# Clearing a stage's semaphores at the head of the next stage, on GpSimd

## The chip, the cores and the metric

One core of one Trainium2 chip runs the whole program. The metric is the device time of one execution in microseconds (us), the median over the timed runs. Lower is better.

## The reference

The input x is 128 x 64 x 256 (batch, node, feature), the adjacency is 64 x 64. Four layers follow one another, and each ends in `x = layernorm(x + layer(x))`:

```python
x = _layernorm(x + _L0_gnn_ref(...))   # spectral filter: eigenvectors U of the graph Laplacian,
                                       # U @ (relu(U.T x W1 + b1) W2 + b2)
x = _layernorm(x + _L1_gnn_ref(...))   # A_hat x, two products with batch norm after each, relu
x = _layernorm(x + _L2_gnn_ref(...))   # graph attention, 4 heads, softmax over 512 edges
x = _layernorm(x + _L3_gnn_ref(...))   # two mixing products with relu, then LSTMs over windows
                                       # of 1, 2, 3 and 4 nodes
```

The change touches none of this arithmetic. It concerns only how the stages of the program are joined.

## The kernel before, in words

The program is written engine by engine, with semaphores set and waited for by hand. It is made of seven stages in a fixed order, each a Python function: `spectral_basis` (the eigenvectors, small serial steps), `spectral_filter`, `batch_normed`, `graph_attention`, `two_products`, `skip_lstms` and `add_and_store` (the final residual, norm and store). The 128 x 64 rows are 64 tiles of 128 rows, worked in 16 groups of 4 tiles in most stages.

A stage is one `nc.Block()`. Inside a block each engine (TensorE, VectorE, ScalarE, GpSimd, SyncE) has its own body of instructions. At the block's end stands a barrier of all engines: every engine but GpSimd drains and adds one to a semaphore, GpSimd waits for all of them and then releases them with a second semaphore. In the trace these instructions carry the line of the block's `with` statement: L202 for `spectral_basis`, L1176 for `spectral_filter`, L1313 for `batch_normed`, L1622 for `graph_attention`, L996 for `two_products`, L2202 for `skip_lstms`, L2387 for `add_and_store`. Nothing of a stage starts before the barrier of the stage ahead of it is passed, on any engine.

Each stage draws its own semaphores from `scope` (L99). When the stage is done they must stand at zero before another stage may take the same numbers, since every stage counts from zero. Before the change, `sem.clear()` (L110 to L115) does it, as the last statement of each stage: it opens a further block, in which only GpSimd has a body, one `sem_clear` for each semaphore of the stage (L115), and every engine passes that block's own barrier (L111). The hardware instruction is called EVENT_SEMAPHORE_RANGE_CLEAR in the trace. The context manager then gives the numbers back, and the next stage starts.

Parts of the following stages that the prediction speaks of. GpSimd's first arithmetic in `batch_normed` is the subtraction at L1320, in `graph_attention` the product at L1649, in `two_products` the copy at L1002. In `skip_lstms` its first instruction is `pool.sem_inc(kept, 2)` (L2340), and VectorE waits for `kept` (L2329) ahead of the first state that it writes in each of 36 groups of windows; GpSimd copies the finished states (L2350). `spectral_filter` and `add_and_store` give GpSimd no body at all. TensorE's first products are at L1184 in `spectral_filter`, L1017 in `two_products`, L2240 in `skip_lstms`, L2406 in `add_and_store`. `program` calls the stages in order and also holds two semaphores of its own that nothing in the kernel clears, `weights_in` and `x_in`.

Of the kernel before, what the change touches and what calls it, by code (L numbers as in the profile page):

```python
# [31 lines left out]
class Chain:  # L32

    def __init__(self, eng, sem, entries):
        self.eng, self.sem, self.entries, self.n, self.turns = eng, sem, entries, 0, 0
# [48 lines left out]
class Mem:  # L85

    def __init__(self, nc, ctx):
        self.nc, self.ctx = nc, ctx
        self.ps = ctx.enter_context(nc.psum_tensor("ps", [P, 8 * 512], F32))  # L90

    def sb(self, name, shape, dt=F32):
# [3 lines left out]
        return self.ctx.enter_context(self.nc.semaphore(name))  # L96

def scope(nc, ctx):  # L99

    held = []

    def sb(name, shape, dt=F32):
        return ctx.enter_context(nc.sbuf_tensor(name, shape, dt))

    def sem(name):
        held.append(ctx.enter_context(nc.semaphore(name)))
        return held[-1]

    def clear():  # L110
        with nc.Block() as block:  # L111
            @block.gpsimd
            def _(pool):
                for s in held:
                    pool.sem_clear(s)  # L115

    sem.clear = clear
    return sb, sem

# [5 lines left out]
def spectral_basis(nc, m, io):  # L126
# [4 lines left out]

    with ExitStack() as ctx:
        sb, sem = scope(nc, ctx)
        at, width = table_slices()
        tab = sb("tab", [N, width])
        T = {k: tab[:, a:b] for k, (a, b) in at.items()}
# [64 lines left out]
        with nc.Block() as block:  # L202
# [261 lines left out]
            def _(dve):  # L464
# [315 lines left out]
                for h in range(2):  # L780
                    q = slice(h * N, (h + 1) * N)
                    link(dve.tensor_copy(m.bd_u[q, q], ps[q, 512:512 + N]))
                    link(dve.tensor_copy(m.bd_ut[q, q], ps[q, 1024:1024 + N]))
        sem.clear()

G = 4
# [174 lines left out]
def two_products(nc, m, io):  # L962
# [7 lines left out]
        return bank.rearrange("p (c r) -> p c r", c=2)  # L970

    with ExitStack() as ctx:
        sb, sem = scope(nc, ctx)
        w = {k: sb(f"last_{k}", [P] + shape)[(slice(None),) * (1 + len(shape))] for k, shape in LAST_WEIGHTS.items()}
        w1, w2 = w["l3_w0"], w["l3_w1"]
        scaled_b1 = sb("l3_scaled_b1", [P, D])
# [19 lines left out]
        with nc.Block() as block:  # L996

            @block.gpsimd
            def _(pool):
                for i in range(GROUPS):  # L1000
                    pool.wait_ge(d_used, i + 1)
                    pool.tensor_copy(pairs_by_nodes(m.T)[:, :, :, :, i * G:(i + 1) * G].rearrange("p k b n t -> p k t (b n)"),  # L1002
                                     both[i % 2][:, :].bitcast(I32).rearrange("p (k t r) -> p k t r", k=2, t=G))\
                        .then_inc(moved, 1)
                pool.wait_ge(moved, GROUPS)
# [104 lines left out]
            def _(dve):  # L1110
# [44 lines left out]
                split.turn(GROUPS - 1, dve, link)  # L1155
                result_rest(GROUPS - 1)
                dve.wait_ge(d_used, GROUPS)
        sem.clear()

def spectral_filter(nc, m):
# [5 lines left out]
    C_PS = ps[:, 1024:2048]  # L1167
    D_PS = [ps[:, 2048 + s * 1024:3072 + s * 1024] for s in range(2)]
    with ExitStack() as ctx:
        sb, sem = scope(nc, ctx)  # L1170
        hid = [sb(f"l0_hid{s}", [P, GR]) for s in range(2)]
        mid = [sb(f"l0_mid{s}", [P, G, D]) for s in range(2)]
        stat = [sb(f"l0_stat{s}", [P, G, 6]) for s in range(2)]
        a_out, hid_in, c_out, mid_in, d_out, added, stat_in, mv_in = (
            sem(f"l0_{k}") for k in ("a_out", "hid_in", "c_out", "mid_in", "d_out", "added", "stat_in", "mv_in"))
        with nc.Block() as block:  # L1176

            @block.tensor
            def _(pe):
                def mix_in(i):  # L1180
                    if i > 1:
                        pe.wait_ge(hid_in, i - 1)
                    for t in range(G):
                        mm = pe.matmul(A_PS[i % 2][:, t * P:(t + 1) * P], m.xw[:, i * G + t, :], m.bd_u[:, :],  # L1184
                                       start=True, stop=True)
                    mm.then_inc(a_out, 1)

                def weights_2(i):
                    pe.wait_ge(hid_in, i + 1)
                    if i:  # L1190
                        pe.wait_ge(mid_in, i)
                    for t in range(G):
                        mm = pe.matmul(C_PS[:, t * D:(t + 1) * D], hid[i % 2][:, t * P:(t + 1) * P], w["l0_w2"][:, 0, :],
                                       start=True, stop=True)
                    mm.then_inc(c_out, 1)

                def mix_out(i):
                    pe.wait_ge(mid_in, i + 1)
                    if i > 1:
                        pe.wait_ge(added, i - 1)  # L1200
                    for h in range(2):
                        mm = pe.matmul(D_PS[i % 2][:, h * GR:(h + 1) * GR], m.bd_ut[:, :], mid[i % 2][:, 2 * h:2 * h + 2, :],
                                       start=True, stop=True)
                    mm.then_inc(d_out, 1)

                mix_in(0)
                for i in range(GROUPS):
                    if i + 1 < GROUPS:
                        mix_in(i + 1)
                    weights_2(i)  # L1210
                    if i:
                        mix_out(i - 1)
                mix_out(GROUPS - 1)

            @block.scalar
            def _(act):
                for i in range(GROUPS):
                    act.wait_ge(a_out, i + 1)
                    if i > 1:
                        act.wait_ge(c_out, i - 1)  # L1220
                    act.activation(hid[i % 2][:, :], A_PS[i % 2], ACT.Relu, bias=w["l0_b1"][:, 0:1]).then_inc(hid_in, 1)

            @block.vector
            def _(dve):
                for name, halves, scale in second_layer(m):
                    dve.scalar_tensor_tensor(halves[:, 1, :, :], m.first[name], scale, halves[:, 0, :, :],
                                             ALU.mult, ALU.subtract)
                dve.wait_ge(m.x_in, 64)

                def bias_2(i):  # L1230
                    dve.wait_ge(c_out, i + 1)
                    if i > 1:
                        dve.wait_ge(d_out, i - 1)
                    dve.tensor_tensor(mid[i % 2][:, :, :], C_PS.rearrange("p (t d) -> p t d", t=G),
                                      w["l0_b2"][:, None, :].broadcast_to([P, G, D]), ALU.add).then_inc(mid_in, 1)

                def aggregate(i):
                    dve.wait_ge(stat_in, i + 1)
                    for t in range(G):
                        ins = dve.bn_aggr(m.mv[:, i * G + t, :], stat[i % 2][:, t, :])  # L1240
                    ins.then_inc(mv_in, 1)

                def residual(i):
                    dve.wait_ge(d_out, i + 1)
                    x = m.X[:, i * G:(i + 1) * G, :]
                    dve.tensor_tensor(x, D_PS[i % 2].rearrange("p (t d) -> p t d", t=G), x, ALU.add).then_inc(added, 1)
                    if i:
                        aggregate(i - 1)
                    dve.wait_ge(added, i + 1)
                    if i > 1:  # L1250
                        dve.wait_ge(mv_in, i - 1)
                    for t in range(G):
                        ins = dve.bn_stats(stat[i % 2][:, t, :], m.X[:, i * G + t, :])
                    ins.then_inc(stat_in, 1)

                for i in range(GROUPS):
                    bias_2(i)
                    if i:
                        residual(i - 1)
                residual(GROUPS - 1)  # L1260
                aggregate(GROUPS - 1)
                dve.wait_ge(mv_in, GROUPS)
        sem.clear()

def batch_normed(nc, m):
# [7 lines left out]
    B_PS = [ps[:, 1024 + h * 512:1536 + h * 512] for h in range(HC)]  # L1274
    O_PS = [ps[:, 1024:2048], ps[:, 2048:3072]]
    with ExitStack() as ctx:
        sb, sem = scope(nc, ctx)
        kept = sb("l1_kept", [P, LAST, HC, GR])
        agg = [sb(f"l1_agg{s}", [P, 2, 2, GR], F16) for s in range(2)]
        hstat = sb("l1_hstat", [P, HC, GROUPS, 6])  # L1280
# [32 lines left out]
        with nc.Block() as block:  # L1313

            @block.gpsimd
            def _(pool):
                for n in range(GROUPS * HC):
                    i, h = divmod(n, HC)
                    pool.wait_ge(hid_high_in, n + 1)
# [113 lines left out]
            def _(dve):  # L1433
# [78 lines left out]
                    residual(i)  # L1512
                aggregate(GROUPS - 1)
                dve.wait_ge(mv_in, GROUPS)
        sem.clear()

HEADS = 4
# [14 lines left out]
def graph_attention(nc, m, io):  # L1533
# [12 lines left out]
    LEAD = BT - 7  # L1546
    PIECES = 4
    with ExitStack() as ctx:
        sb, sem = scope(nc, ctx)
        w = {k: sb(f"graph_{k}", [P] + shape)[(slice(None),) * (1 + len(shape))] for k, shape in ATTENTION_WEIGHTS.items()}  # L1550
        ends_i = sb("ends_i", [P, 2, EC], I32)
        rows_i = sb("rows_i", [P, 2, EDGES], I32)
# [69 lines left out]
        with nc.Block() as block:  # L1622
# [18 lines left out]

            @block.gpsimd
            def _(pool):
                for q in range(BLOCKS):
                    for k in range(CHUNKS - 1):
                        v = q * CHUNKS + k
# [283 lines left out]
            def _(dve):  # L1930
# [112 lines left out]
                for q in range(BLOCKS):  # L2043
# [59 lines left out]
                    for t in range(BT + 2):  # L2103
# [12 lines left out]
                        if q + 1 < BLOCKS:  # L2116
                            if t == LEAD + 3:
                                split_queries(after)
                            if t == LEAD + 6:
                                keep_turned_rest(after + 1)  # L2120
        sem.clear()

SKIPS = 4
# [11 lines left out]
def skip_lstms(nc, m, io):  # L2136
# [5 lines left out]

    ps, T = m.ps, m.T
    with ExitStack() as ctx:
        sb, sem = scope(nc, ctx)

        wx = [sb("wx0", [P, 8 * D]), m.first_x_weights]
        wh = sb("wh", [P, 8 * D])
# [53 lines left out]
        with nc.Block() as block:  # L2202
# [134 lines left out]

            @block.gpsimd
            def _(pool):
                pool.sem_inc(kept, 2)  # L2340
                for p in range(1, SKIPS + 1):
                    nb, nw, C, n = shape(p)
# [14 lines left out]
                        for slot in range(alternate(p)):  # L2357
                            keep(turn * alternate(p) + slot, slot)
                pool.wait_ge(kept, groups[SKIPS] + 2)
        sem.clear()  # L2360

def add_and_store(nc, m, out):
# [5 lines left out]
    SLOTS = 4  # L2369
    ps, halves = m.ps, halves_by_nodes(m.T)  # L2370
    with ExitStack() as ctx:
        sb, sem = scope(nc, ctx)
        eye16 = sb("end_eye16", [P, P], F16)
        stat = [sb(f"end_stat{s}", [P, G, 8]) for s in range(SLOTS)]
        var, root, inv, corr, shift = ([sb(f"end_{k}{s}", [P, G]) for s in range(SLOTS)]
# [9 lines left out]
            return ps[:, (g % SLOTS) * 1024:(g % SLOTS + 1) * 1024]  # L2385

        with nc.Block() as block:  # L2387

            @block.sync
            def _(sp):  # L2390
# [187 lines left out]
```

## Time and profile before

| | before |
|---|---|
| device time, median of 3 runs | 2512.13 us (2510.56 to 2514.17) |
| the profiled execution's own time | 2511.58 us |
| its span, first to last instruction | 2509.8 us |
| TensorE busy | 2091.6 us (83%) |
| VectorE busy | 1612.5 us (64%) |
| ScalarE busy | 1076.8 us (43%) |
| GpSimd busy | 275.0 us (11%) |

Register, branch, semaphore and DMA-issuing instructions are not counted as busy. The clearing of semaphores is of that kind, so no busy figure of the table holds it: it can be seen only as idle time of the engines with arithmetic, and in the views that list one source line with all its instructions. The median is 0.55 us above the profiled execution.

### The profile page before, as it was taken

Reading aid. Unit: us, or ns where it says so; the run is one execution under the profiler, and the core shown is the slowest. Engines: PE = TensorE matmul, PEld = TensorE weight load, DVE = VectorE, ACT = ScalarE, POOL = GpSimd, SP = SyncE. Lnnn points to the kernel's source line nnn. Section 1 sums busy time; section 2 is a strip of 40 time slices with the busy share of each in tenths; the row PEclk is TensorE's granted clock in tenths of the full one; section 3 lists DMA queues with packets and bytes.
Section 4 is the critical chain, followed back from the end, with each engine's and each line's share of the span. In section 5 each row is a group of like instructions: output and inputs, shape, how many; then the busy total and the mean of one; then the engine's idle time right before and its main releaser. Section 6 shows DMA issues by size and latency. Waiting matters only on the chain. (4 is left out here: it accounts for less than half of the span.)

```text
span 2509.8 us, 36744 instructions
## 1 busy us (share of the span) xinstructions
PE 2091.6 (83%) x12734; PEld 1206.7 (48%) x12734; DVE 1612.5 (64%) x5029; ACT 1076.8 (43%) x1972; POOL 275.0 (11%) x291
## 2 busy tenths in 40 slices
PE   5676223298988598989987998999999999999988
PEld 3444113275634444454545774444446666544446
DVE  5555888876588888677775765665445444444337
ACT  2222101015766355555454445764445544434337
POOL 0000000000066001001010212431110000000000
PEclk9999986599999599999999999999999999999999
DMA  7000000000000000000002232000000000000003
GB/s 256 1 1 1 0 34 34 1 1 1 1 1 1 28 2 1 1 1 1 2 1 68 95 133 87 0 17 0 0 0 34 0 0 0 17 0 0 0 0 135
DMA packets 21399, 60.05 MB, mean 24 GB/s; under 512 B 3923, under 2 KB 13011, under 8 KB 16915
## 3 DMA queue, kind: packets, MB, share of 16 engines
q1 hardware_dynamic: 19158, 50.01, 5.6%
q0 software_dynamic: 2112, 8.39, 1.0%
q8 instruction: 72, 1.18, 0.2%
q14 instruction: 57, 0.47, 0.1%
HBM read 43.69 MB, written 14.71 MB: 23 GB/s over the span
## 5 line engine op out<-in xcount | busy, mean ns | idle before, releaser
L2285 ACT ACTIVATE gate<-ps,lstm_bias,lstm_scale 128x512 f32<-128x512 f32 (+1 forms) x504 | 352.5, 722 | 373.4 <-PE ps L2251 353.1
L2251 PE MATMUL ps<-state,wh 128*128 128x512 f16 (+1 forms) x1728 | 322.4, 346 | 0.0
L2240 PE MATMUL ps<-T,wx 128*128 x1392 | 304.4, 377 | 0.5 <-ACTq L2293 0.5
L2240 PE MATMUL ps<-T,wx_first 128*128 x1632 | 281.8, 330 | 14.1 <-ACTq L2274 9.4
L2251 PEld LDWEIGHTS ps<-state,wh 128*128 128x128 f16 x1728 | 168.8, 98 | 147.8
L2319 DVE TENSOR_TENSOR gate<-gate 128x512 f32<-128x512 f32 (+1 forms) x72 | 43.9, 610 | 293.3 <-ACT gate L2285 285.2
L2240 PEld LDWEIGHTS ps<-T,wx_first 128*128 128x128 f16 x1632 | 156.5, 96 | 136.6 <-issue 21.3
L2240 PEld LDWEIGHTS ps<-T,wx 128*128 128x128 f16 x1392 | 133.1, 96 | 168.6 <-issue 1.0
L2350 POOL COPY T<-state 128x512 f16 (+1 forms) x144 | 121.7, 907 | 791.4 <-DVE state L2334 791.4
L2332 DVE SCALAR_TENSOR_TENSOR gate<-gate 128x512 f32<-128x512 f32 (+1 forms) x144 | 102.1, 709 | 95.1 <-ACT gate L2295 95.1
L2295 ACT ACTIVATE gate<-cell 128x512 f32<-128x512 f32 (+1 forms) x144 | 83.7, 581 | 79.2 <-DVE cell L2317 56.8
L1320 POOL TENSOR_TENSOR l_kept<-l_kept,l_agg 128x512 f16<-128x512 f32 x64 | 80.1, 1284 | 335.0 <-DVE l_agg L1462 335.0
L447 PE MATMUL ps<-tab,big 64*64 64x64 f32 x12 | 2.8, 338 | 127.3 <-DVE big L733 127.3
L1675 PE MATMUL ps<-l_w_halves,l_xt 128*128 128x260 f16 (+1 forms) x768 | 100.0, 281 | 9.2 <-DVE l_xt L1961 9.2
L809 ACT ACTIVATE X<-X,norm_shift,norm_scale 128x256 f32<-128x256 f32 x192 | 104.3, 594 | 5.7 <-DVE norm_shift L828 5.7
L2334 DVE TENSOR_TENSOR state<-gate,state 128x512 f16<-128x512 f32 (+1 forms) x144 | 91.6, 636 | 5.0
L1675 PEld LDWEIGHTS ps<-l_w_halves,l_xt 128*128 128x128 f16 x768 | 71.2, 99 | 47.0 <-DVE l_xt L1961 26.7
L1976 DVE TENSOR_SCALAR leaky<-ps 128x512 f32<-128x512 f32 x128 | 81.8, 680 | 7.4 <-PE ps L1686 7.4
L1341 PE MATMUL ps<-l_agg,l_w_halves 128*128 128x512 f16 x384 | 85.3, 379 | 0.7 <-DVE l_agg L1453 0.7
L1353 PE MATMUL ps<-l_agg,l_w_halves 128*128 128x512 f16 x256 | 77.3, 383 | 8.3 <-POOL l_kept L1320 8.3
L1855 ACT ACTIVATE leaky<-ps 128x512 f32<-128x512 f32 x128 | 69.5, 595 | 20.8 <-PE ps L1686 20.8
L2333 DVE CAST state<-gate 128x512 f16<-128x512 f32 (+1 forms) x144 | 69.9, 486 | 4.9
(514 smaller groups left out, 3749.4 us busy)
## 6 DMA issues: line engine op xcount, KB each, us to landing
split_raw<-in_l_split SPq DMA_DIRECT2D x14, 1024.0 KB, 4.9
X<-in_x POOLq DMA_DIRECT2D x4, 2048.0 KB, 24.6
x_turned<-in_x_t SPq DMA_DIRECT2D x4, 2048.0 KB, 16.8
out<-end_done SPq DMA_DIRECT2D x16, 512.0 KB, 2.9
split<-split_halves SPq DMA_DIRECT2D x6, 1024.0 KB, 4.8
wh<-split SPq DMA_DIRECT2D x3, 1024.0 KB, 4.7
wx<-split SPq DMA_DIRECT2D x2, 1024.0 KB, 6.8
l_w<-in_l_w SPq DMA_DIRECT2D x2, 512.0 KB, 10.6
```

The source lines that it names most:

```text
L809: ins = nc.scalar.activation(x, x, ACT.Identity, bias=m.norm_shift[:, bass.ds(u, 1)], scale=m.norm_scale[:, bass.ds(u, 1)])
L1320: pool.tensor_tensor(low(i, h), after(i, h), high(n), ALU.subtract).then_inc(hid_low_in, 1)
L1341: mm = pe.matmul(B_PS[h], m.l1_w1[:, a, k, h * P:(h + 1) * P], agg[i % 2][:, b, k, :], start=k == 0 and a + b == 0, stop=k == 1 and a == 1)
L1675: mm = pe.matmul(bank(0 if j else query_banks[u % 2])[:, cols], xt[:, a, c, :], w_halves[:, b, c, of], start=n + c == 0, stop=n + c == 3)
L1976: ts(leaky[GATHERED[j]][:, :], bank(2 + GATHERED[j]), 0.0, None, ALU.max).then_inc(leaky_in, 1)
L2240: mm = pe.matmul(bank, w_x[:, a, k, col:col + P], x, start=k == 0 and a + b == 0, stop=t == 0 and k == 1 and a == 1)
L2251: mm = pe.matmul(gate_bank(c, q), w_h[:, a, k, col:col + P], state[last][:, b, k, 0:C], start=False, stop=k == 1 and a == 1)
L2285: ins = nc.scalar.activation(gate[c][q][:, 0:C], ps[:, (c * 4 + q) * 512:(c * 4 + q) * 512 + C], ACT.Tanh if q == 2 else ACT.Sigmoid, bias ...
L2295: nc.scalar.activation(tanh_c[c][:, 0:C], cell[:, c, 0:C], ACT.Tanh).then_inc(tanh_in, 1)
L2332: ch.link(nc.vector.scalar_tensor_tensor(h, go, HALVES_TOP, h, ALU.mult, ALU.mult))
L2334: tt(low, h, high, ALU.subtract).then_inc(state_in, 1)
L2350: ins = pool.tensor_copy(rows[:, k, :, p - 1:p - 1 + (nw - 1) * p + 1:p, bass.ds(i * (nb // 2), nb // 2), s], windows(state[(p - 1 + slot) ...
```

## The change

The semaphores of a stage are kept in an exit stack of their own (`signals`) and stay allocated one stage longer. In place of `sem.clear()` each stage ends with `sem.leave()`, which emits no instruction: it frees the numbers of the stage before, and hands this stage's semaphores on in `m.previous_sems`. The next stage's GpSimd body begins with `clear_previous`, which clears them one by one. `spectral_filter` and `add_and_store` get a GpSimd body for this. `spectral_basis` has nothing to clear, and the semaphores of `add_and_store` are cleared by nothing in the kernel. The seven blocks at L111 are gone with their barriers.

```diff
@@ class Mem
         self.nc, self.ctx = nc, ctx
+        self.previous_signals, self.previous_sems = ExitStack(), []
@@
-def scope(nc, ctx):
-
-    held = []
+def clear_previous(m, pool):
+    for s in m.previous_sems:
+        pool.sem_clear(s)
+
+
+def scope(nc, m, ctx):
+
+    held, signals = [], ExitStack()
...
     def sem(name):
-        held.append(ctx.enter_context(nc.semaphore(name)))
+        held.append(signals.enter_context(nc.semaphore(name)))
         return held[-1]
...
-    sem.clear = clear
+    def leave():
+        m.previous_signals.close()
+        m.previous_signals, m.previous_sems = signals, held
+
+    sem.clear, sem.leave = clear, leave
     return sb, sem
@@ each of the seven stages
-        sb, sem = scope(nc, ctx)
+        sb, sem = scope(nc, m, ctx)
...
-        sem.clear()
+        sem.leave()
@@ two_products, and in the same way batch_normed and graph_attention
             @block.gpsimd
             def _(pool):
+                clear_previous(m, pool)
                 for i in range(GROUPS):
@@ skip_lstms
             @block.gpsimd
             def _(pool):
+                clear_previous(m, pool)
                 pool.sem_inc(kept, 2)
@@ spectral_filter and add_and_store, which had no body for GpSimd
+            @block.gpsimd
+            def _(pool):
+                clear_previous(m, pool)
```

## Rows read from the trace of the kernel before

**Rows 1.** The page, span and each engine's busy us, share and instructions.

```profile
span 2509.8 us, 36744 instructions
PE 2091.6 (83%) x12734; PEld 1206.7 (48%) x12734; DVE 1612.5 (64%) x5029; ACT 1076.8 (43%) x1972; POOL 275.0 (11%) x291
```

**Rows 2.** The page, chain that ended last, share of the span by engine.

```profile
PE 2%; ACT 0%; DVE 0%; issue 0%; ACTq 0%
```

**Rows 3.** Line L115 in seven windows: engine, op, count, ns min/median/max, first and last start.

```profile
L115 POOLq EVENT_SEMAPHORE_RANGE_CLEAR  x53: 44/44/48, 501.3 to 505.4; - x53
...
L115 POOLq EVENT_SEMAPHORE_RANGE_CLEAR  x8: 44/44/44, 583.3 to 583.8; - x8
...
L115 POOLq EVENT_SEMAPHORE_RANGE_CLEAR  x28: 44/44/44, 850.7 to 852.9; - x28
...
L115 POOLq EVENT_SEMAPHORE_RANGE_CLEAR  x61: 44/44/44, 1333.1 to 1337.3; - x61
...
L115 POOLq EVENT_SEMAPHORE_RANGE_CLEAR  x34: 44/44/44, 1524.0 to 1526.4; - x34
...
L115 POOLq EVENT_SEMAPHORE_RANGE_CLEAR  x15: 44/44/44, 2436.5 to 2437.8; - x15
...
L115 POOLq EVENT_SEMAPHORE_RANGE_CLEAR  x13: 44/44/44, 2508.6 to 2509.5; - x13
```

**Rows 4.** Line L111 in the same windows: SyncE passes the clearing block's barrier.

```profile
L111 SPq EVENT_SEMAPHORE  x1: 17/17/17, 505.7 to 505.7; - x1
...
L111 SPq EVENT_SEMAPHORE  x1: 17/17/17, 584.1 to 584.1; - x1
...
L111 SPq EVENT_SEMAPHORE  x1: 17/17/17, 853.2 to 853.2; - x1
...
L111 SPq EVENT_SEMAPHORE  x1: 17/17/17, 1337.6 to 1337.6; - x1
...
L111 SPq EVENT_SEMAPHORE  x1: 17/17/17, 1526.7 to 1526.7; - x1
...
L111 SPq EVENT_SEMAPHORE  x1: 17/17/17, 2438.1 to 2438.1; - x1
...
L111 SPq EVENT_SEMAPHORE  x1: 17/17/17, 2509.7 to 2509.7; - x1
```

**Rows 5.** Line L202: SyncE passes the first stage's own barrier.

```profile
L202 SPq EVENT_SEMAPHORE  x1: 17/17/17, 501.3 to 501.3; - x1
```

**Rows 6.** Timeline of VectorE across the first join: start, us, operation, idle before.

```profile
500.65 0.23 DVE L783 COPY bd_ut<-ps 64x64 f32<-64x64 f32 x1
505.79 1.28 DVE L1226 SCALAR_TENSOR_TENSOR l_w_halves<-l_w,scales,l_w_halves 128x1024 f16<-128x1024 f32 x1 [4.91 <-PEq L111]
```

**Rows 7.** Timeline of GpSimd: its first arithmetic in the fifth stage.

```profile
1368.71 1.99 POOL L1002 COPY T<-l_both 128x1024 int32<-128x1024 int32 x1 [61.83 <-DVE l_both L1142]
```

**Rows 8.** Lines L2340 and L2329: the increment of kept, and VectorE's waits for it.

```profile
L2340 POOLq EVENT_SEMAPHORE  x1: 17/17/17, 1526.7 to 1526.7; - x1
...
L2329 DVEq FUSED_REGOPS  x36: 46/46/46, 1533.0 to 2363.8; - x36
```

**Rows 9.** Stretches: busy us of PE, PEld, DVE, ACT, POOL; granted clock, DMA share, GB/s.

```profile
505.70:510.00 4.30, 4.21 (x18) 4.15 (x19) 2.48 (x2) 1.11 (x2) 0.00 (x0) 0.51 0.00 0
...
1337.70:1346.20 8.50, 3.73 (x16) 3.44 (x16) 2.62 (x10) 6.60 (x13) 0.00 (x0) 0.50 0.59 201
...
1526.70:1531.40 4.70, 4.23 (x12) 1.60 (x13) 0.67 (x4) 1.28 (x1) 0.00 (x0) 0.59 0.62 192
...
2438.20:2442.00 3.80, 3.49 (x11) 2.09 (x12) 0.66 (x3) 1.28 (x1) 0.00 (x0) 0.52 0.02 4
```

**Rows 10.** DMA queues, 1531 to 2430 us: packets, MB, share of 16 engines.

```profile
q8 instruction: 7, 0.11, 0.1%
q14 instruction: 4, 0.03, 0.0%
```

**Rows 11.** The page, DMA issues: KB each, us to landing.

```profile
out<-end_done SPq DMA_DIRECT2D x16, 512.0 KB, 2.9
```

More of the change, by code:

```diff
@@ L972, in two_products @@
     with ExitStack() as ctx:
-        sb, sem = scope(nc, ctx)
+        sb, sem = scope(nc, m, ctx)
         w = {k: sb(f"last_{k}", [P] + shape)[(slice(None),) * (1 + len(shape))] for k, shape in LAST_WEIGHTS.items()}
@@ L1157, in _ @@
                 dve.wait_ge(d_used, GROUPS)
-        sem.clear()
+        sem.leave()
 def spectral_filter(nc, m):
@@ L1169, in spectral_filter @@
     with ExitStack() as ctx:
-        sb, sem = scope(nc, ctx)
+        sb, sem = scope(nc, m, ctx)
         hid = [sb(f"l0_hid{s}", [P, GR]) for s in range(2)]
@@ L1262, in _ @@
                 dve.wait_ge(mv_in, GROUPS)
-        sem.clear()
+        sem.leave()
 def batch_normed(nc, m):
@@ L1276, in batch_normed @@
     with ExitStack() as ctx:
-        sb, sem = scope(nc, ctx)
+        sb, sem = scope(nc, m, ctx)
         kept = sb("l1_kept", [P, LAST, HC, GR])
@@ L1514, in _ @@
                 dve.wait_ge(mv_in, GROUPS)
-        sem.clear()
+        sem.leave()
 HEADS = 4
@@ L1548, in graph_attention @@
     with ExitStack() as ctx:
-        sb, sem = scope(nc, ctx)
+        sb, sem = scope(nc, m, ctx)
         w = {k: sb(f"graph_{k}", [P] + shape)[(slice(None),) * (1 + len(shape))] for k, shape in ATTENTION_WEIGHTS.items()}
@@ L1643, in _ @@
             def _(pool):
+                clear_previous(m, pool)
                 for q in range(BLOCKS):
@@ L2120, in _ @@
                                 keep_turned_rest(after + 1)
-        sem.clear()
+        sem.leave()
 SKIPS = 4
@@ L2144, in skip_lstms @@
     with ExitStack() as ctx:
-        sb, sem = scope(nc, ctx)
+        sb, sem = scope(nc, m, ctx)
         wx = [sb("wx0", [P, 8 * D]), m.first_x_weights]
@@ L2339, in _ @@
             def _(pool):
+                clear_previous(m, pool)
                 pool.sem_inc(kept, 2)
@@ L2359, in _ @@
                 pool.wait_ge(kept, groups[SKIPS] + 2)
-        sem.clear()
+        sem.leave()
 def add_and_store(nc, m, out):
@@ L2371, in add_and_store @@
     with ExitStack() as ctx:
-        sb, sem = scope(nc, ctx)
+        sb, sem = scope(nc, m, ctx)
         eye16 = sb("end_eye16", [P, P], F16)
@@ L2387, in add_and_store, with _ @@
         with nc.Block() as block:
+            @block.gpsimd
+            def _(pool):
+                clear_previous(m, pool)
             @block.sync
```

## The prediction

> **What bounds the kernel now.** I read the page first. It says that no engine bounds the whole: TensorE is busy 83% of the span, VectorE 64%, GpSimd 11% [rows 1]. The chain that ended last names engines for only 2% of the span [rows 2]: followed back, it stops at the join ahead of the last stage, because a barrier of all engines cuts the program there. So the kernel is a sum of seven stages with joins between them, and a microsecond taken from a join is a microsecond of the whole, whichever engine bounds the stage behind it. That makes the joins the place to read next. VectorE's timeline across the first join shows one: its last copy of the first stage starts at 500.65 us, its next operation at 505.79, with 4.91 us idle that line L111 ended [rows 6]. No engine with arithmetic works in between.
>
> Line L115 then says what fills it: GpSimd clears one semaphore after another, 53, 8, 28, 61, 34, 15 and 13 of them at the seven joins, 212 in all [rows 3]. Line L111 says when the clearing block's barrier is passed [rows 4], and L202 that the stage's own barrier is passed at 501.3 us, the tenth in which the first clear begins [rows 3, 5]. So the first clear marks where the stage itself is over, and the passing of L111 where the next stage may begin.
>
> **The change, part by part. Removed: the clearing block.** From the first clear to the passing of L111 [rows 3, 4]:
> first join 505.7 - 501.3 = 4.4 us; second 584.1 - 583.3 = 0.8; third 853.2 - 850.7 = 2.5; fourth 1337.6 - 1333.1 = 4.5; fifth 1526.7 - 1524.0 = 2.7; sixth 2438.1 - 2436.5 = 1.6; after the last stage 2509.7 - 2508.6 = 1.1. The sum is 17.6 us. With starts rounded to a tenth it is good to a few tenths.
>
> The same time splits into three. The 61 clears take 4.2 us for 60 steps, 0.07 us each; 212 at 0.07 are 14.8 us. The 53 clears take 4.1 us where 52 steps at 0.07 are 3.64: some 0.4 us more, and by the same sum the group of 28 (2.2 against 1.9) and the group of 15 (1.3 against 1.0) hold 0.3 us more each [rows 3]. I read these three extra pieces, 1.0 us together, as GpSimd waiting for its own next instructions, since a clear waits for nothing else. The rest, 17.6 - 14.8 - 1.0 = 1.8 us over seven blocks, is the second barrier, about 0.25 us each.
>
> **Added and moved: the clears in front of GpSimd's work.** They run at 0.07 us each from the start of the next stage, so GpSimd is late there by 53, 8, 28, 61, 34 and 15 times 0.07 = 3.7, 0.6, 2.0, 4.3, 2.4 and 1.1 us, plus a few tenths where instructions are late. What is queued behind them? In the stage with most, `two_products`, GpSimd's first arithmetic comes at 1368.71 us after 61.83 us idle [rows 7], 31 us behind the barrier at 1337.6 [rows 4]; 4.3 us vanish in it. `batch_normed` and `graph_attention` have the same order, a first wait for VectorE, with fewer clears. `spectral_filter` and `add_and_store` give GpSimd nothing else, and last some 78 us (505.7 to 583.3) and 70 us (2438.1 to 2508.6) [rows 3, 4], so their closing barriers find GpSimd done.
>
> The tight place is `skip_lstms`. There the 34 clears stand ahead of the increment of `kept` at L2340, now done at 1526.7 us, and VectorE first waits for it at L2329 at 1533.0 [rows 8], 6.3 us behind the barrier. With the clears the increment comes 2.4 to 2.8 us behind the barrier. So 3.5 us are left, cost 0; without that cover it would cost those 2.4 us once. TensorE waits for `kept` only from the second window length on. The clears are done by GpSimd's instruction sequencer and move no data; they can only keep GpSimd itself. No DMA is issued in a moved step. SyncE's loads at a stage's start are released by the same barrier as everything else and come earlier with it.
>
> **Exposed at the new starts.** One cost the trace of before doesn't show. While GpSimd cleared, the other four engines stood at L111 with their next instructions coming up behind; at the six starts they now go straight on. If one of them needs instructions that aren't there, it stalls as GpSimd did, 0.3 to 0.4 us [rows 3]. From below the cost is 0: behind L111's 505.7 VectorE started at 505.79 without a lag [rows 4, 6], and four of GpSimd's seven groups ran without one. From above it is one stall for each of six starts on each of two engines that lead there one after the other, 12 x 0.35 = 4.2 us. GpSimd stalled in three of seven groups, so I take the nearest: about a third of the six, two stalls, 0.7 us. A gain beyond the 17.6 us has no reason in it, except through the clock, below.
>
> The Trainium skill has a rule that speaks against the change here. By the rule alone every start could stall, which is the first rival below and its time; by the row three of seven groups did, and the sum stands on the row. The same page's section "The launch sequence" says that the runtime zeroes user semaphores before and after a kernel, by which leaving the last 13 uncleared would cost nothing; no run here shows it.
>
> **The clock.** At four of the starts TensorE works at half clock for its first microseconds: the granted clock is 0.51 of full over 505.7 to 510.0, 0.50 over 1337.7 to 1346.2, 0.59 over 1526.7 to 1531.4, 0.52 over 2438.2 to 2442.0 [rows 9], that is at 1.2 and not 2.4 GHz. From 0.52 over 3.8 us follows that full clock came back in the last 0.15 us. Shorter idle time can bring it back earlier or, measured from the stage's start, later. I take 0 in the sum. From below, if the clock came back at the same moments as now though the work starts earlier, each start would run longer at half clock by the time saved ahead of it, 16.5 us over the six, and lose half of that where TensorE leads: 8.2 us. From above, if TensorE stayed at full clock over these four starts, it would win half of its busy time in the rows, (4.2 + 3.7 + 4.2 + 3.5)/2 = 7.8 us, again only where it leads.
>
> **The sum.** 17.6 - 0.7 = 16.9 us. The profiled execution took 2511.58 us, 1.8 more than its span of 2509.8 [rows 1]; that remainder stays. 2511.6 - 16.9 = 2494.7, and the median of the runs lies 0.55 above the profiled execution: 2495.2 us, 0.67% less. A change under 0.2%, 5.0 us, couldn't be told from none.
>
> **Rivals.** First, instructions come late at every new start. For it speaks that GpSimd's stalls are there [rows 3]; against it that at most one fell in a group. At 12 stalls the gain is 17.6 - 4.2 = 13.4 us: 2498.7 us.
>
> Second, the clock eats half of it, as worked out from below: 17.6 - 8.2 = 9.4 us, 2502.7 us. For it: half clock is there at the starts [rows 9]. Against it: the rows place the clock's return after TensorE's work began, as if it followed the work, and in `skip_lstms` ScalarE and a DMA set the pace of the first microseconds.
>
> Third, the change doesn't do all that it says: the clears leave the path, but some second barrier stays at each join. Then 1.8 us come back: 15.8 us gained, 2496.3 us. Against it: the diff removes the block that the barrier belongs to.
>
> Fourth, the other side. Every engine's code moves by the removed instructions. `skip_lstms` runs 36 groups of windows in loops [rows 8], and in 900 us of it only 7 and 4 instruction packets are fetched [rows 10]: each turn runs from code already held. If a loop body came to lie so that its code is fetched anew each turn, the price per turn is between a stall of 0.35 us (12.6 us in all, still a gain of 5.0) and a full DMA, of which the shortest on the page takes 2.9 us [rows 11]: 36 x 2.9 = 104 us, 2512.1 - 17.6 + 104 = 2599 us. It turns to slower from 17.6/36 = 0.49 us per turn. Against it: the shift is a few instructions on each engine but GpSimd, and the fetches of before show wide room.
>
> **Chances.** The forecast with its own range 2492 to 2498 has 0.75; late instructions at most starts 0.08; the clock 0.09; barriers left 0.04; a loop's code 0.02. The last 0.02 is a larger gain, by the clock. The range reaches from 2490.5, six tenths of the clock's upper bound beyond the forecast, to 2500.0, half way to the clock's rival. Faster by over 0.2% (below 2507.1) holds in all cases but the loop's and a part of the clock's: 0.95. Within 0.2%: 0.03. Slower: 0.02.
>
> **What would show it.** Line L111 and the clearing block's barrier must be gone, and the clears stand in six groups, 199 in all, behind the stages' own barriers, beside the other engines' work. Each later stage's first operation must come 0.1 to 0.5 us behind the own barrier of the stage ahead, and the span must be 2493 us or near. The idle time of VectorE at the first join must fall from 4.91 to about 0.6 us. In `skip_lstms` the increment of `kept` must come some 2.4 us behind the barrier and before VectorE asks for it. Stalls show as a lag of one engine behind the barrier without a releaser; the clock's share as half-clock stretches that end later behind the stage's start. The prediction is wrong if stages grow inside: if the sum of the joins falls by 17 us and the span doesn't.

## The result: 16.2 us faster by the medians, and the profile after

The changed kernel takes 2495.34 us in the median of 4 runs (2494.54 to 2497.18), the kernel before 2511.51 us in 4 (2510.56 to 2514.17): ratio 0.993, 95% interval 0.9918 to 0.9943. That is 16.2 us less by the medians. In the profiled executions it is 2494.81 against 2511.58 us, 16.8 less. Forecast were 2495.2 us and 16.9 us less.

One thing has to be put right first. The text ahead of the prediction says that all seven stages now end in `sem.leave()` and that all seven clearing blocks are gone. That was misread. `add_and_store` has no such line in the diff: its last statement is still `sem.clear()` (L2491 of the changed kernel), and the clearing block and its barrier behind the last stage are still there. Six joins were emptied, not seven.

The page of the changed kernel, and line L102, the clears at the heads of the stages (engine, operation, count, duration in ns, first and last start in us), answering to [rows 3]:

```profile
span 2493.0 us, 36677 instructions
...
L102 POOLq EVENT_SEMAPHORE_RANGE_CLEAR  x53: 44/44/48, 501.0 to 505.1; - x53
...
L102 POOLq EVENT_SEMAPHORE_RANGE_CLEAR  x8: 44/44/44, 578.2 to 578.7; - x8
...
L102 POOLq EVENT_SEMAPHORE_RANGE_CLEAR  x28: 44/44/44, 845.0 to 847.2; - x28
...
L102 POOLq EVENT_SEMAPHORE_RANGE_CLEAR  x61: 44/44/44, 1324.2 to 1328.4; - x61
...
L102 POOLq EVENT_SEMAPHORE_RANGE_CLEAR  x34: 44/44/44, 1510.6 to 1513.2; - x34
...
L102 POOLq EVENT_SEMAPHORE_RANGE_CLEAR  x15: 44/44/44, 2420.4 to 2421.4; - x15
...
L121 POOLq EVENT_SEMAPHORE_RANGE_CLEAR  x13: 44/44/44, 2491.5 to 2492.7; - x13
```

The same 212 clears run at the same 0.07 us each. Where they lie is told by SyncE's passing of each stage's own barrier, in the same kernel; it answers to [rows 4, 5]:

```profile
L212 SPq EVENT_SEMAPHORE  x1: 17/17/17, 501.0 to 501.0; - x1
...
L1187 SPq EVENT_SEMAPHORE  x1: 17/17/17, 578.2 to 578.2; - x1
...
L1328 SPq EVENT_SEMAPHORE  x1: 17/17/17, 845.0 to 845.0; - x1
...
L1638 SPq EVENT_SEMAPHORE  x1: 17/17/17, 1324.1 to 1324.1; - x1
...
L1006 SPq EVENT_SEMAPHORE  x1: 17/17/17, 1510.5 to 1510.5; - x1
...
L2219 SPq EVENT_SEMAPHORE  x1: 17/17/17, 2420.4 to 2420.4; - x1
...
L2405 SPq EVENT_SEMAPHORE  x1: 17/17/17, 2491.5 to 2491.5; - x1
...
L117 SPq EVENT_SEMAPHORE  x1: 17/17/17, 2493.0 to 2493.0; - x1
```

Each of the first six groups of clears begins where a stage ends and ends far ahead of the next barrier. Only at the end do clears (L121) still stand between two barriers, 1.5 us from 2491.5 to 2493.0. VectorE's timeline at the first join shows what the other engines do meanwhile (start, us, operation, idle before), against 4.91 us idle in [rows 6]:

```profile
500.33 0.23 DVE L793 COPY bd_ut<-ps 64x64 f32<-64x64 f32 x1
501.10 2.48 DVE L1241 SCALAR_TENSOR_TENSOR l_w_halves<-l_w,scales,l_w_halves 128x1024 f16<-128x1024 f32 x2 [0.54 <-PEq L212]
```

The whole account, from the times at which SyncE passes the barriers in the two traces (us, in hundredths, so that it closes):

| stage | length before | length after | join behind it before | after |
|---|---|---|---|---|
| spectral_basis | 501.31 | 500.99 | 4.36 | 0 |
| spectral_filter | 77.59 | 77.18 | 0.81 | 0 |
| batch_normed | 266.60 | 266.80 | 2.53 | 0 |
| graph_attention | 479.85 | 479.16 | 4.57 | 0 |
| two_products | 186.38 | 186.40 | 2.65 | 0 |
| skip_lstms | 909.84 | 909.86 | 1.62 | 0 |
| add_and_store | 70.45 | 71.12 | 1.16 | 1.47 |
| sum | 2492.02 | 2491.51 | 17.70 | 1.47 |

The joins give 16.2 us, the stages 0.5. Where the stages' differences come from is read below, under the clock.

### The profile page after: what moved, and what is told of

It reads as the page before. It is cut to its first block and busy times, and to the rows that moved or that the text cites. A ratio compares the mean times of both kernels' runs of the same rounds, so it can differ in the third digit from the quotient of the medians.

```text
span 2493.0 us, 36677 instructions
## 1 busy us (share of the span) xinstructions
PE 2096.2 (84%) x12734; PEld 1211.1 (49%) x12734; DVE 1614.1 (65%) x5029; ACT 1076.9 (43%) x1972; POOL 275.7 (11%) x291
```

## Experiments

**The barrier pair or the clears.** The kernel before with one instruction for each run of consecutive numbers (`runs_of`, not shown, makes ranges of them):

```diff
-                for s in held:
+                for s in runs_of(held):
                     pool.sem_clear(s)
```

> The kernel before, with its seven clearing blocks and their barriers kept, but consecutive semaphore numbers cleared by one instruction: 9 clears in place of 212. Theory (the time of a join is the number of clears times 0.07 us, plus late instructions, plus 0.25 us of barrier, all of it on the path): 203 fewer clears are 14.2 us, the three stalls of GpSimd go too, 1.0 us; the joins fall from 17.7 to about 2.5 us and the time from 2511.5 to about 2496.3 us. Rival (the barrier pair, not the clears, is what costs): the joins stay above 10 us and less than 7 us are gained.

It took 2501.09 us (2497.37 to 2503.19, 4 runs), beside 2513.85 of the kernel before on that chip: ratio 0.9952 (0.9935 to 0.9968). The 2496.3 us expected were missed by 4.8. The clears of this kernel, all and that of the fourth join alone, and the fourth join's barrier:

```profile
L127 POOLq EVENT_SEMAPHORE_RANGE_CLEAR  x9: 47/117/369, 501.3 to 2497.4; - x9
...
L127 POOLq EVENT_SEMAPHORE_RANGE_CLEAR  x1: 369/369/369, 1326.9 to 1326.9; - x1
...
L123 SPq EVENT_SEMAPHORE  x1: 17/17/17, 1327.5 to 1327.5; - x1
```

The seven joins fell from 17.7 to 3.4 us by the trace, with all barriers kept. So the clears are what costs, and the barrier pair is the small part. The 0.9 us by which the joins miss the forecast are nearly all in the range instruction itself: the nine take 1.46 us together, 369 ns of it for the 61 numbers. The span fell less than the joins, 12.1 us and not 14.3, because the stages of this execution were 2.2 us longer: 1.3 in `skip_lstms`, 0.8 in `add_and_store`, 0.5 each in `spectral_filter` and `batch_normed`, and `graph_attention` 0.9 shorter. The clock has a part in that, below.

**More of it.** The kernel before with `for s in held + held`.

> The kernel before with each semaphore cleared twice, 424 clears. Theory: 212 more at 0.0708 us, 15.0 us, and one or two more stalls of 0.35 us at the joins: they grow from 17.7 to 32.7 to 34 us, and the span with them, to about 2525 to 2527 us, while the seven stages keep their lengths within 1 us each. Rival (part of a join's time is hidden by something that must pass anyway, such as instructions that come up for the other engines): the stages behind get shorter as the joins get longer, and the span grows by clearly less than the joins.

One execution took 2528.89 us, beside 2513.85 of the kernel before on that chip. Its page, its clears, and the fourth join:

```profile
span 2527.1 us, 36956 instructions
...
L115 POOLq EVENT_SEMAPHORE_RANGE_CLEAR  x424: 44/44/48, 501.2 to 2526.7; - x142
...
L115 POOLq EVENT_SEMAPHORE_RANGE_CLEAR  x122: 44/44/44, 1341.3 to 1350.2; - x122
...
L111 SPq EVENT_SEMAPHORE  x1: 17/17/17, 1350.5 to 1350.5; - x1
```

The fourth join grew from 4.6 to 9.2 us, the seven from 17.7 to 32.4. The span grew by 17.3. No stage shortened by more than 0.5 us (`spectral_filter`), and the seven are 2.6 us longer together; 1.0 each was expected at most, and `graph_attention` took 1.6 more and `batch_normed` 1.2. So with 14.3 us less and 14.7 us more in the joins, the span moved with them to within 2.2 and 2.6 us, the stages' own changes. Nothing useful was seen to hide in a join.

**A barrier alone.** The changed kernel with an empty block ahead of each hand-over:

```diff
     def leave():
+        with nc.Block():
+            pass
         m.previous_signals.close()
```

> The changed kernel with an empty block at the end of each of the six stages that hand their semaphores on: a second barrier and nothing else, clears still at the head of the next stage. Theory: 0.24 us for each of six, 1.4 us: 2496.8 us. Rival (a fixed cost of a second barrier is much larger when GpSimd is free, or zero): under 0.3 or over 3 us.

2497.25 us (2496.22 to 2503.46, 4 runs), 1.9 more than the changed kernel; the intervals of the ratios overlap (0.9927 to 0.9962 against 0.9918 to 0.9943), so the size is read from the trace, the stage's own barrier and then the empty block's:

```profile
L1330 SPq EVENT_SEMAPHORE  x1: 17/17/17, 846.0 to 846.0; - x1
...
L124 SPq EVENT_SEMAPHORE  x1: 17/17/17, 846.3 to 846.3; - x1
```

0.33 us each, six of them 2.0 us, where 1.4 were expected. A second barrier is neither free nor dear. Had it stayed, the gain would have been some 14 us.

**The last block.** The changed kernel with `sem.leave()` in `add_and_store` too, which is the kernel that the prediction had in mind:

> The changed kernel with the last stage's clearing block taken away as well, its 13 semaphores cleared by nothing. Theory: the join behind the last stage, 1.47 us in the changed kernel's trace, goes: the span ends at the last stage's own barrier, 2493.9 us. Rival (what follows the kernel's last instruction takes up the 1.5 us, so that only the span falls): the span falls by 1.5 us and the time stays at 2495.3 us.

> The changed kernel without the last clearing block, again. Its first profiled execution took 1.99 us more than its span where the others take 1.79 more, so the theory now says that 1.2 of the 1.4 us of that join are won: about 2494.1 us beside the changed kernel's 2495.3. Rival: within 0.3 us of it, something behind the kernel's last instruction takes it up.

The first time it took 2495.70 us (2494.27 to 2497.08), the second 2494.86 (2493.40 to 2499.81) beside 2494.59 of the changed kernel. By the medians there is no gain, which misses both theories, and the interval of each ratio (0.9916 to 0.9949, 0.9913 to 0.9940) holds the changed kernel's. The traces say more. The block is gone, the program ends with the last stage's own barrier, and the last stage is 71.07 us long as in the changed kernel. The span of the first is 2492.3 us at a time of 2494.27, that of the second 2497.8 at 2499.81: 2.0 us outside the span, in both, against 1.8 in every profiled execution of a kernel that keeps the block. (Two later kernels without it have 2.0 and 2.4.) So at least 0.2 us of the block's 1.2 to 1.5 come back behind the last instruction, and by the traces 1.0 to 1.3 us should be won. No measured time shows that gain. It is smaller than the differences between executions: the second profiled one was 5.5 us longer in its span than that of the changed kernel beside it, although it had less to do.

**How much cover the clears have.** The changed kernel with `clear_previous` four times at the head of `skip_lstms`:

> The changed kernel with the 34 clears at the head of skip_lstms written four times, 136 clears, still ahead of the increment of kept. Theory (the clears are hidden as long as GpSimd is done before VectorE needs kept, some 7.7 us behind the barrier, since VectorE then still has to wait for ScalarE's tanh): 136 x 0.0708 = 9.6 us plus one to three stalls of 0.35, so kept comes 10 to 10.7 us behind the barrier and skip_lstms grows from 909.9 us by 2.3 to 3.0 us. Rival A (the clears in a stage's body cost others nothing at any length, as VectorE catches up): it stays at 909.9. Rival B (the clears are never hidden): it grows by the 102 extra clears, 7.2 us or more.

The 136 clears of this kernel, VectorE's first product with tanh in it, and the same product in the changed kernel:

```profile
L102 POOLq EVENT_SEMAPHORE_RANGE_CLEAR  x136: 44/44/44, 1512.0 to 1522.1; - x136
...
L2349 DVE SCALAR_TENSOR_TENSOR gate<-gate x144: 507/692/1084, 1522.3 to 2418.6; 128x512 f32<-128x512 f32 x96, 128x336 f32<-128x336 f32 x48
```

```profile
L2346 DVEq FUSED_REGOPS  x36: 46/46/46, 1517.3 to 2347.6; - x36
...
L2349 DVE SCALAR_TENSOR_TENSOR gate<-gate x144: 507/692/1083, 1518.6 to 2415.1; 128x512 f32<-128x512 f32 x96, 128x336 f32<-128x336 f32 x48
```

One execution took 2497.25 us. The barriers were passed at 1511.9 and 1510.5 us, so the product comes 10.4 us behind instead of 8.1: 2.3 late. `skip_lstms` took 911.9 us, 2.1 more than the 909.9 of the changed kernel; 2.3 to 3.0 were expected. Both rivals fall: the clears aren't free at any length, and they are hidden up to the point that the chain of waits sets. In the changed kernel the last of the 34 clears stands at 1513.2 (the increment of `kept`, next in the program, has no record of its own there) and VectorE asks at 1517.3: 4 us of cover are left, and then 1.3 more, in which VectorE waits for ScalarE anyway.

**The clock.** What is left are the differences between equal stages. `add_and_store` takes 71.1 us in the changed kernel, its repeat, the two without the last block and the one with empty blocks, 71.3 in the one with range clears, and 70.3 to 70.5 in the kernel before, in the one with clears twice and in the one with late `kept`. In the first six of these executions TensorE's half clock (1.2 GHz) ends 5.1 to 6.3 us behind the stage's start, in the last three 3.6 to 3.8. Stretches of the changed kernel (us; busy us with count of PE, PEld, DVE, ACT, POOL; granted clock; DMA share and rate), the starts of `graph_attention`, `skip_lstms` and `add_and_store` up to the return of the clock:

```profile
845.00:859.40 14.40, 5.34 (x23) 3.85 (x24) 7.83 (x29) 4.54 (x9) 0.00 (x0) 0.50 0.38 120
...
1510.50:1514.80 4.30, 3.80 (x10) 1.37 (x11) 0.67 (x4) 0.41 (x1) 0.00 (x0) 0.50 0.56 166
...
2420.40:2426.10 5.70, 5.32 (x18) 2.99 (x19) 0.99 (x3) 1.28 (x1) 0.00 (x0) 0.50 0.01 3
```

and of the kernel before, the starts of the last stage and of `graph_attention`:

```profile
2438.10:2441.80 3.70, 3.29 (x11) 2.09 (x12) 0.46 (x2) 1.28 (x1) 0.00 (x0) 0.50 0.02 4
...
853.20:871.70 18.50, 8.95 (x40) 5.81 (x40) 10.81 (x41) 5.31 (x11) 0.00 (x0) 0.50 0.32 93
```

The last stage runs 5.7 us at 1.2 GHz in place of 3.7 and is 0.7 us longer. The plainest case is `spectral_filter`, where TensorE works from the first tenth of a microsecond on: in all twelve profiled executions its half clock ends 2.95 to 6.09 us behind the start, and its length grows evenly with that, from 76.96 to 78.49 us, 0.49 us for each microsecond at half clock. Its 0.4 us between the two kernels (77.59 and 77.18) are 4.3 against 3.4 us at half clock.

In the second execution without the last block `graph_attention` has 21.8 us at half clock and takes 482.0 us, and `two_products` has 14.2 and takes 188.2 instead of 186.4. But the repeat of the changed kernel has 17.7 us at half clock (last line) and `graph_attention` takes 478.6 us, less than the 479.2 with 14.4:

```profile
847.00:868.80 21.80, 13.08 (x59) 7.75 (x60) 13.50 (x45) 7.37 (x15) 0.00 (x0) 0.50 0.27 78
...
1329.00:1343.20 14.20, 8.22 (x23) 5.59 (x24) 2.63 (x10) 8.50 (x15) 0.00 (x0) 0.52 0.60 194
...
844.60:862.30 17.70, 8.96 (x40) 5.81 (x40) 10.82 (x41) 4.93 (x10) 0.00 (x0) 0.50 0.32 96
```

So the first stretch alone doesn't tell that stage's length. Two more things differ between executions there. TensorE's first product waits for a load and comes 5.0 to 6.5 us behind the barrier, and the half clock comes back several times inside the stage. Counted from the first product, the stage takes 472.7 to 473.1 us in the seven executions (without idle products at its head) that have 44.9 to 45.6 us at half clock in the whole stage, 474.1 with 49.3 (the kernel before), 475.6 with 52.1, and 477.0 with 56. The 0.7 us between the two kernels are then 1.4 us that go with less half clock, and 0.7 us lost to a later load. That is a reading across executions; no experiment separates the two.

To see whether the clock is the cause and not a companion, TensorE was given products that nothing reads, in the time in which it waits for the join:

```diff
+def keep_warm(pe, bank, weights, moving, count):
+    for _ in range(count):
+        pe.matmul(bank, weights, moving, start=True, stop=True)
@@ two_products, end of TensorE's body
                 mix_out(GROUPS - 1)
+                keep_warm(pe, A_PS[:, 0:P], m.bd_adj[:, :], m.bd_adj[:, :], 48)
@@ skip_lstms, end of TensorE's body
+                pe.wait_ge(gates_in, gates[SKIPS])
+                keep_warm(pe, ps[:, 0:512], w_h[:, 0, 0, 0:P], w_h[:, 0, 0, 0:512], 26)
```

> The changed kernel with idle products on TensorE that nothing reads, 48 of 128x128 at the end of two_products and 26 of 128x512 at the end of skip_lstms, in the time in which TensorE waits for the join. Theory (what is left of the variation between the two kernels is the half clock at the stages' starts, 4.3 us of it in skip_lstms and 5.7 us in add_and_store): with TensorE kept at full clock, skip_lstms falls from 909.9 by 1.5 to 2 us and add_and_store from 71.1 by 2 to 2.9 us; the whole to about 2491 us. Rival (the starts are led by ScalarE's table load and a DMA, and the clock is of no account): both keep their lengths within 0.3 us.

2501.86 us (2499.35 to 2503.84, 4 runs), ratio 0.9953 (0.9935 to 0.9970) against the changed kernel's 0.993 (0.9918 to 0.9943): nothing gained, and every run above the changed kernel's. Its timeline of TensorE at the end of `two_products`:

```profile
1508.70 2.05 PE L1074 MATMUL ps<-bd_adj,l_mid 128*128 128x128 f32 x16 [1.38 <-DVE l_mid L1154]
1510.59 10.88 PE L103 MATMUL ps<-bd_adj 128*128 128x128 f32 x96
```

The 48 products stand there as 96, two for each f32 product, and take 10.9 us where some 6 were free: `two_products` went to 192.9 us. Not all of these 6.5 us are theirs. This execution also had 14.3 us at half clock at the head of that stage, as the one above that took 188.2 us:

```profile
1328.70:1343.00 14.30, 8.23 (x23) 5.61 (x24) 2.63 (x10) 8.50 (x15) 0.00 (x0) 0.52 0.58 193
```

That leaves some 4.7 us for the idle products. The rest went the way of the theory, though by less than expected: `skip_lstms` 909.1 us (0.7 shorter, 1.5 to 2 expected) and `add_and_store` 69.3 (1.9 shorter, 2 to 2.9 expected). So the next had half as many, and no last block:

> The changed kernel once more, as the mark for the three kernels that run beside it. Expected 2495.3 us as before, within 1 us, and stages of the same lengths within 1 us each.

> As e6_warm, with 24 idle products of 128x128 at the end of two_products in place of the 48 that ran 5 us past the stage's end, and without the last clearing block. Theory: two_products is back at 186.4 us, skip_lstms at 909.1, add_and_store near 69.2 as in e6_warm; against the changed kernel that is 0.7 + 1.9 us by the clock and 1.2 by the last block: about 2491.5 us. Rival (idle products cost elsewhere what they bring): no less than 2494 us.

> As e7_warm_short, with idle products also at the end of spectral_filter (16) and at the head of batch_normed (16), graph_attention (16) and two_products (14), each in time in which TensorE waits. Theory: the half clock of 3.5, 14 and 10 us at these three starts shrinks, and TensorE leads there for a part of it: batch_normed 1 us, graph_attention 1 to 3 us, two_products 1 to 2 us shorter, 2487 to 2489 us. Rival (ScalarE's norms and the loads lead these starts): the three stages keep their lengths within 0.5 us and the time is that of e7_warm_short.

Side by side: the changed kernel 2494.59 us (2494.10 to 2496.01, ratio 0.9926, 0.9913 to 0.9940), the short one 2492.26 (2491.05 to 2496.21, ratio 0.9917, 0.9903 to 0.9930), the one with idle products everywhere 2495.94 (2493.14 to 2497.28, ratio 0.9928, 0.9915 to 0.9942). The starts of the last stage and of `skip_lstms` in the short one:

```profile
2421.60:2427.30 5.70, 5.27 (x28) 3.89 (x29) 2.30 (x9) 1.28 (x1) 0.00 (x0) 1.00 0.00 0
...
1512.00:1516.30 4.30, 3.80 (x18) 1.82 (x19) 0.68 (x4) 0.39 (x1) 0.00 (x0) 1.00 0.59 171
```

TensorE stays at 2.4 GHz; in 5.7 us of the last stage it does 28 products in place of 18. `two_products` is at 186.4 us, `skip_lstms` at 909.6, `add_and_store` at 69.3. This kernel has the lowest median of all, 2.3 us under the changed one, though the intervals overlap. At the last stage the clock is shown to be worth 1.8 to 1.9 us: all three kernels with idle products ahead of it take 69.2 to 69.3. In `skip_lstms` they take 909.1 to 909.6 us, against 909.5 to 910.1 in the five executions with 3.5 to 4.7 us at half clock and the clears of the changed kernel. That is some 0.4 us, hardly more than the scatter. A longer stretch costs more: with 6.5 us at half clock, in the kernel with range clears, the stage took 911.1.

The kernel with idle products at more starts was expected at 2487 to 2489 us and missed that. `batch_normed` and `graph_attention` gained nothing (267.1 and 479.4 us, against 266.7 and 478.6 of the changed kernel beside it), and `two_products` lost 2.9 us. At the head of `graph_attention` only 4.5 and 3.4 us of half clock were left. Counted from its first real product, 6.2 us behind the barrier, the stage still takes 473.2 us, much as with 14 to 18 us of it. The stretches at the start of `two_products`:

```profile
1325.20:1331.50 6.30, 4.53 (x36) 4.18 (x37) 2.63 (x10) 4.35 (x8) 0.00 (x0) 1.00 0.54 143
...
1331.50:1341.70 10.20, 8.48 (x20) 4.75 (x19) 0.00 (x0) 4.09 (x8) 0.00 (x0) 0.50 0.49 182
```

The head of the stage runs at full clock, and then the half clock comes for 10.2 us, now over real work. Here the idle products ahead of a stretch with gaps only moved the fall of the clock. Theory and rival both miss: nothing was won at the three starts, and one of them lost.

## Why the prediction came out

**The joins are on the path, one for one.** Right within what the stages themselves vary, and shown twice: by fewer clears (joins 14.3 us shorter, span 12.1) and by more (14.7 longer, span 17.3). The 0.07 us per clear stood up in every trace.

**Seven joins, 17.6 us.** Wrong by one term. The seventh join was counted with 1.1 us, and it wasn't removed; it even took 1.47 in this execution, with GpSimd stopping for 0.3 us among its 13 clears. Six joins gave 16.5. Had all seven gone, the traces of that kernel say 1.0 to 1.3 us more; the medians don't show them.

**Exposed at the new starts, 0.7 us.** Wrong: 0. What a barrier releases directly starts as far behind it as it did behind L111, VectorE 0.1 us at the first join (501.10 behind 501.0), and so at all six to within 0.03 us. What waits for a load starts 0.4 us later in `skip_lstms` (VectorE, ScalarE) and 0.7 later in `graph_attention` (TensorE). The same places vary by 0.6 and 1.6 us among all the kernels here, with the clearing blocks and without, so that isn't the change. GpSimd does stall among its clears, but beside the others' work. The rule of the Trainium skill that was weighed here (page "Runtime: NRT & Kernel Launch", section "Instruction fetch mechanics": a taken branch out of the window that is held stalls the engine for a fetch) would have made late each start whose branch left that window. No stall of another engine is seen at any of the six; what was seen are GpSimd's stops within straight rows of clears. These two terms nearly cancel, 1.1 us of gain counted that wasn't there and 0.7 us of cost counted that wasn't either. The rest of the closeness is luck as well: the stages' 0.5 us, which nobody had forecast, and a median that lay 0.53 us above the profiled execution where 0.55 had been added.

**The clears' cover.** Right. The last clear came 2.7 us behind the barrier, one stop of 0.3 us in it. The forecast 3.5 us of cover at `kept` are 4.1 by the trace, and `skip_lstms` took 909.86 us against 909.84. The price of losing the cover was measured: 2.1 us where GpSimd was 2.3 late.

**The clock, 0 taken.** Small in the sum by chance: 0.7 us lost in the last stage, 0.4 won in `spectral_filter`, and in `graph_attention`, by the reading above, some 1.4 won with a load taking 0.7 back. That half of a half-clock stretch is lost where TensorE leads was right: 0.49 in `spectral_filter`. The bounds of 8 us either way were wide enough, but shorter idle time didn't decide: in the four stages of [rows 9] TensorE's first product runs at half clock after the change as before it. The upper end of the range was called half way to this rival; half way from 2495.2 to 2502.7 is 2499.0, not 2500.0. The half-clock stretch ends at another distance behind the stage's start from one execution to the next, and the stages that it touches are those whose lengths differ. That the clock also makes most of the spread between runs of one kernel, 2 to 7 us here, is argued from the profiled executions, not shown for the others.

**The rivals.** The second barrier was priced 1.8 us for seven and measured 2.0 for six. Its mechanism does stand in the result, at one join: the clearing block of the last stage was left. The loop whose code is fetched anew didn't come up, `skip_lstms` kept its length.

## What to carry to other kernels

Where a program is cut by barriers of all engines, add up what lies between the last operation of one part and the first of the next: here it was paid in full, however idle the engines looked. Bookkeeping of that kind belongs on an engine with nothing due at the head of the next part, after a look at its first increment that others wait for. Before counting removed pieces, count the edits in the diff: a figure that comes out right can hide a piece that never left.

## What the hardware showed that was not expected

One clear of a range of numbers isn't one clear's price. It takes about 6 ns for each number in it: 68 ns for 8, 181 for 28, 369 for 61, against 44 ns for a clear of one number and 71 ns from one to the next. In the kernel before that alone took the joins from 17.7 to 3.4 us.

GpSimd stops for 0.3 to 0.35 us in the middle of rows of clears that wait for nothing, in four of seven groups in the changed kernel and in three before, while no other engine stopped at a barrier's far side. The place in the code sets these stops, not the time. Counted over all of GpSimd's recorded instructions they come behind the 68th, the 196th, the 324th and the 452nd, 128 apart, wherever a row of clears lies there, and behind the 792nd, after the loops of `skip_lstms`. In the row of 136 clears two fall 128 clears apart. That is so in the kernel before, the changed one and those with clears twice and with late `kept`. Each of their 13 stops is followed by a packet of 8 KB on an instruction queue, which starts 1.1 to 1.8 us behind the clear before the stop, when the stop is over. So they belong to the fetching of GpSimd's own instructions, as the prediction read them, but they don't last until that packet has landed.

An f32 product of 128x128 is recorded as two and takes 0.227 us at full clock, 10.88 us for 48. And TensorE's clock can be held through a wait of 6 us by products that nothing reads, for a gain only where TensorE leads what follows: 1.8 to 1.9 us in the last stage, none in `batch_normed` and `graph_attention`.
